# Routed experts: gates stored with the rows, one expert's row added by an accumulating gather, the other gathered and summed on VectorE

**Trace summary.** One profiled execution on the slowest core, in us unless ns is written; L12 is line 12 of the kernel. 1 busy time (PEld: TensorE's weight loads), 2 busy tenths in 40 slices (PEclk: granted clock), 3 DMA queues, 4 the chain that ended last, 5 costly groups with the idle time before them and its releaser, 6 DMA issues. The chain is left out here.

```text
span 2822.4 us, 58720 instructions
## 1 busy us (share of the span) xinstructions
PE 2414.0 (86%) x18056; PEld 1255.5 (44%) x18056; DVE 2018.8 (72%) x4416; ACT 1454.8 (52%) x1949; POOL 1004.2 (36%) x1279
## 2 busy tenths in 40 slices
PE   5739999999999999999999999988109999999950
PEld 2313343343433433433433433327108788888840
DVE  4539998998998998998998999926304544454446
ACT  3403666666666666766666766672104444444420
POOL 5613342332432432422423423332371433333026
PEclk9956999999999999999999999998559999999985
DMA  8996011011011011111111111002331211220124
GB/s 218 223 163 239 17 41 42 18 41 41 19 44 36 23 40 36 26 38 36 30 33 36 35 34 29 1 1 67 136 109 67 103 62 67 73 80 30 32 61 142
DMA packets 167838, 180.95 MB, mean 64 GB/s; under 512 B 26392, under 2 KB 150296, under 8 KB 167448
## 3 DMA queue, kind: packets, MB, share of 16 engines
q1 hardware_dynamic: 140360, 116.04, 16.4%
q10 hardware_dynamic: 16896, 29.63, 3.5%
q0 software_dynamic: 10320, 31.99, 3.3%
HBM read 115.32 MB, written 61.87 MB: 63 GB/s over the span
## 5 line engine op out<-in xcount | busy, mean ns | idle before, releaser
L765 DVE TENSOR_REDUCE part<-mx_ps 128x1 f32<-128x512 f32 (+1 forms) x2048 | 1240.6, 651 | 131.9 <-PE mx_ps L538 106.2
L709 ACT ACTIVATE prob<-sc_ps 128x1024 f32<-128x1024 f32 x1024 | 992.0, 1021 | 465.6 <-PE sc_ps L563 275.7
L538 PE MATMUL mx_ps<-kmax,qop 96*128 96x512 f16 (+3 forms) x2400 | 710.8, 349 | 49.8 <-DMA qop<-scratch_qs 45.8
L575 PE MATMUL acc<-prob,vals 128*32 128x512 f32 x4096 | 546.1, 605 | 5.9 <-POOL prob L835 5.9
L538 PEld LDWEIGHTS mx_ps<-kmax,qop 96*128 96x128 f16 x2400 | 209.7, 98 | 593.0 <-DVE part L765 330.7
L807 POOL TENSOR_SCALAR_AFFINE_SELECT prob<-prob 128x256 f32<-128x256 f32 x256 | 103.9, 406 | 1009.9 <-ACT prob L709 1009.9
L1337 PE MATMUL gu<-xh,half 128*128 128x256 f16 (+1 forms) x3744 | 397.4, 259 | 5.8 <-DVE xh L1431 5.8
L563 PE MATMUL sc_ps<-qop,kexp 97*128 97x512 f16 (+3 forms) x1280 | 360.3, 347 | 4.0 <-ACT joint L709 0.8
L1337 PEld LDWEIGHTS gu<-xh,half 128*128 128x128 f16 x3744 | 328.5, 98 | 46.6 <-issue 13.1
L1448 DVE SCALAR_TENSOR_TENSOR hid<-gu,ball,act_out 128x256 f32<-128x256 f32 (+1 forms) x312 | 140.4, 450 | 290.8 <-ACT act_out L1389 289.6
L560 PE MATMUL sc_ps<-qop,kexp 97*128 97x512 f16 (+3 forms) x1152 | 327.9, 348 | 4.6 <-ACT prob L709 4.1
(11 more groups left out here) (146 smaller groups left out, 1934.7 us busy)
## 6 DMA issues: line engine op xcount, KB each, us to landing
qop<-scratch_qs SPq DMA_DIRECT2D x480, 64.0 KB, 2.3
raw<-in_w ACTq DMA_DIRECT2D x16, 1024.0 KB, 10.7
scratch_xs<-zero POOLq DMA_DIRECT2D x23, 512.0 KB, 13.2
xin<-scratch_xs SPq DMA_DIRECT2D x41, 256.0 KB, 2.7
scratch_qs<-stg SPq DMA_DIRECT2D x16, 512.0 KB, 6.8
scratch_vs<-vst SPq DMA_DIRECT2D x32, 256.0 KB, 7.6
raw<-in_wg ACTq DMA_DIRECT2D x8, 1024.0 KB, 5.3
scratch_ys<-yout SPq DMA_DIRECT2D x29, 256.0 KB, 2.2
```

The source lines that it names most:

```text
L538: last = nc.tensor.matmul(bank[:, col:col + width], q(cls), kmax[0:NSPLIT, h, run[0] * P:run[0] * P + width], start=True, stop=True, skip_ ...
L575: last = nc.tensor.matmul(acc[32 * h:32 * h + 32, :], vals[:, key_block(c, step), h, :], prob[:, (2 * step + h // 2) % NP, h % 2, :], star ...
L709: nc.scalar.activation(into, sc_ps[:, pair, :, :], ACT.Exp, scale=SCALE).then_inc(exped, 1)
L765: nc.vector.reduce_max(into, mx_ps[:, pos % NM, 0:width], AX).then_inc(slot_free, 1)
```

**Starting point.**

| what | us |
|---|---|
| time, median of 3 runs (lowest to highest) | 2828.12 (2825.63 to 2830.33) |
| profiled execution, its own time | 2824.35 |
| its span in the trace | 2822.4 |
| PE busy | 2414.0 (86%) |
| DVE busy | 2018.8 (72%) |
| ACT busy | 1454.8 (52%) |
| POOL busy | 1004.2 (36%) |

**Reference program.**

```python
# x: (2, 2048, 256); E = 8 experts, K = 2 per token, F = 1024
x = _layernorm(x + attention(x))
probs = jax.nn.softmax(jnp.einsum('bsd,ed->bse', x, router_w), axis=-1)
token_probs, probs_idx = jax.lax.top_k(probs, K)
gates = jnp.sum(token_probs[..., None] * jax.nn.one_hot(probs_idx, E), axis=-2)
for e in range(E):
    y = jax.nn.gelu(x @ wg_w[e].T + wg_b[e], approximate=False)
    h = y * (x @ w1_w[e].T + w1_b[e])
    acc = acc + (h @ w2_w[e].T + w2_b[e]) * gates[..., e:e + 1]
out = _layernorm(x + acc)
```

**Patch.** A row of xs becomes 264 values wide: after the 256 values of x1 stand the eight gates of the token, zero but for its two experts. Each expert block loads the gates of its rows, picks the expert's own and multiplies its output by it before the store to ys. The smaller and the larger of a token's two slots are kept too. The smaller never lies in the last expert, so GpSimd issues its 32 gathers during the last expert, when the seventh expert's stores have landed, each with an add into x1. In stage_combine GpSimd gathers only the larger slot's rows, VectorE adds x1 and takes the statistics, and ScalarE writes the normalized rows. ys is set to zero from its row 0. The lines left out declare tiles and semaphores and take arguments along.

```diff
 NTOK = B * S
+XW = C + E
...
-        zero = sb("zero", [P, 4 * C], F32)
+        zero = sb("zero", [P, 4 * XW], F32)
...
             pool.wait_ge(kexp_in[3], 16 * 4)
             zeros = 0
-            for t, r0 in ((g["xs"], 0), (g["ys"], NTOK * 2)):
+            for t, r0 in ((g["xs"], 0), (g["ys"], 0)):
                 for r in range(r0, t.shape[0], P * 4):
-                    pool.dma_start(t[r:r + P * 4].rearrange("(p a) n -> p (a n)", p=P), zero[:, :]).then_inc(zeros_out, 16)
+                    pool.dma_start(t[r:r + P * 4].rearrange("(p a) n -> p (a n)", p=P), zero[:, 0:4 * t.shape[1]]
+                                   ).then_inc(zeros_out, 16)
                     zeros += 1
             def keep(tile, sign, op):
...
             link(V.reduce_sum(row[:, :], expd[:, :, :], AX))
             link(V.reciprocal(row[:, :], row[:, :]))
             link(V.tensor_tensor(probs[:, :, :], expd[:, :, :], wide(row[:, :]), ALU.mult))
+            aside(V.tensor_copy(prob_all[:, :, :], probs[:, :, :]))
             dve.wait_ge(const_in, 48)
             for k in range(2):
-                link(V.reduce_max(gates[:, k, :], probs[:, :, :], AX))
-                link(V.tensor_tensor(work[:, :, :], probs[:, :, :], wide(gates[:, k, :]), ALU.is_equal))
+                link(V.reduce_max(top[:, :], probs[:, :, :], AX))
+                link(V.tensor_tensor(work[:, :, :], probs[:, :, :], wide(top[:, :]), ALU.is_equal))
                 link(V.tensor_tensor(work[:, :, :], work[:, :, :], order[:, :, :], ALU.mult))
                 link(V.reduce_max(row[:, :], work[:, :, :], AX))
                 link(V.tensor_tensor(chosen[:, k], work[:, :, :], wide(row[:, :]), ALU.is_equal))
...
                     link(V.scalar_tensor_tensor(out=probs[:, :, :], in0=chosen[:, 0], scalar=-2.0, in1=probs[:, :, :],
                                                 op0=ALU.mult, op1=ALU.add))
             V.tensor_tensor(both[:, :, :], chosen[:, 0], chosen[:, 1], ALU.add).then_inc(hot, 1)
+            dve.wait_ge(hot, 1)
+            V.tensor_tensor(x1[:, :, C:XW], prob_all[:, :, :], both[:, :, :], ALU.mult).then_inc(placed, 1)
             dve.wait_ge(counted, 1)
             aside(V.tensor_copy(rank[:, :, :].rearrange("p t e -> p (t e)"), r_ps[:, 0, :]))
...
                                         scalar=float(P), in1=rank[:, :, :], op0=ALU.mult, op1=ALU.add))
             for k in range(2):
                 link(V.tensor_tensor(work[:, :, :], rank[:, :, :], chosen[:, k], ALU.mult))
-                link(V.reduce_sum(slotf[:, :], work[:, :, :], AX))
-                V.tensor_copy(slots[:, k, :], slotf[:, :]).then_inc(placed, 1)
-                dve.wait_ge(placed, k + 1)
+                link(V.reduce_sum(slotf[:, k, :], work[:, :, :], AX))
+                V.tensor_copy(slots[:, k, :], slotf[:, k, :]).then_inc(placed, 1)
+                dve.wait_ge(placed, k + 2)
+            for k, op in enumerate((ALU.min, ALU.max)):
+                link(V.tensor_tensor(ends[:, k, :], slotf[:, 0, :], slotf[:, 1, :], op))
+                V.tensor_copy(slots[:, 2 + k, :], ends[:, k, :]).then_inc(placed, 1)
+                dve.wait_ge(placed, k + 4)
             link(V.tensor_tensor(whole[:, :], first[:, 1], whole[:, :], ALU.add))
             aside(V.tensor_copy(bounds[:, 0:E], first[:, 1]))
...
         def _(pool):
             for k in range(2):
-                pool.wait_ge(placed, k + 1)
+                pool.wait_ge(placed, k + 2)
                 for t in range(NT):
                     pool.indirect_dma_start(out=g["xs"], out_offset=bass.IndirectOffsetOnAxis(ap=slots[:, k, t:t + 1], axis=0),
                                             in_=x1[:, t, :], in_offset=None).then_inc(sent, 16)
             pool.wait_ge(bounded, 1)
             limits["POOL"] = load_bounds(pool, bounds)
             pool.wait_ge(sent, 16 * 2 * NT)
-def stage_experts(nc, d, g, w, bounds, starts, limits_of):
+            pool.wait_ge(placed, 5)
+def stage_experts(nc, d, g, w, x1, slots, bounds, starts, limits_of):
...
                 return sp.value_load(starts[0:1, bass.ds(blk, 1)], min_val=0, max_val=units * P)
             def load_x(row):
-                sp.dma_start(xin[:, :, :], g["xs"][bass.ds(row, BLK)].rearrange("(i p) n -> p i n", p=P)
+                sp.dma_start(xin[:, :, :], g["xs"][bass.ds(row, BLK), 0:C].rearrange("(i p) n -> p i n", p=P)
                              ).then_inc(x_in, 16)
+            def load_gates(row):
+                sp.dma_start(gate_in[:, :, :], g["xs"][bass.ds(row, BLK), C:XW].rearrange("(i p) n -> p i n", p=P)
+                             ).then_inc(gates_in, 16)
             def move(blk, rows):
                 sp.wait_ge(x_turned, blk + 2)
                 load_x(first_row(blk + 2))
                 own_row = first_row(blk, UNITS - 2)
+                sp.wait_ge(gate_set, blk + 1)
+                load_gates(first_row(blk + 1))
                 sp.wait_ge(y_ready, blk + 1 + 1)
                 sp.dma_start(g["ys"][bass.ds(own_row, rows)].rearrange("(i p) n -> p i n", p=P), yout[:, 0:rows // P, :]
                              ).then_inc(y_out, 16)
             sp.dma_start(ident[:, :], d["c_ident"]).then_inc(const_in, 16)
             load_x(0)
+            load_gates(0)
             sp.dma_start(ball[:, 0], d["bg"]).then_inc(const_in, 16)
             sp.dma_start(ball[:, 1], d["b1"]).then_inc(const_in, 16)
             sp.dma_start(b2[:, :, :].rearrange("p e n -> p (e n)"), d["b2"].to_broadcast([P, E * C])).then_inc(const_in, 16)
...
             def down_product(blk, f, par, rows):
                 pe.wait_ge(h_low, blk * FT + f + 1)
                 if f == 0:
-                    pe.wait_ge(y_ready, blk + 1)
+                    pe.wait_ge(y_summed, blk + 1)
                 for i in range(rows // P):
                     for k, (wp, hp) in enumerate(HALVES):
                         last = nc.tensor.matmul(y_ps[:, i, :], hh[:, f, hp, i * P:(i + 1) * P],
...
                                                        ALU.subtract)
                 last.then_inc(w_low, 1)
+            pool.wait_ge(y_out, limits[0][E - 1] * 16 + 16)
+            pool.sem_inc(passed_w, 1)
+            for t in range(NT):
+                pool.indirect_dma_start(out=x1[:, t, 0:C], out_offset=None, in_=g["ys"],
+                                        in_offset=bass.IndirectOffsetOnAxis(ap=slots[:, 2, t:t + 1], axis=0),
+                                        compute_op=ALU.add).then_inc(lower_in, 16)
+            pool.wait_ge(lower_in, 16 * NT)
         @block.vector
         def _(dve):
             def turned_low(blk):
...
                             nc.vector.tensor_tensor(hh[:, f - 1, 1, 0:rows], hid[:, (f - 1) % 4, 0:rows],
                                                     hh[:, f - 1, 0, 0:rows], ALU.subtract).then_inc(h_low, 1)
                     turned_low(blk + 1)
+                    dve.wait_ge(gates_in, blk * 16 + 16)
+                    nc.vector.tensor_copy(gate_of[:, :, :], gate_in[:, :, e:e + 1]).then_inc(gate_set, 1)
                     dve.wait_ge(down, blk * FT + FT + 8)
+                    some = slice(0, rows // P)
+                    nc.vector.tensor_tensor(ysum[:, some, :], y_ps[:, some, :],
+                                            b2[:, e:e + 1, :].to_broadcast([P, rows // P, C]), ALU.add
+                                            ).then_inc(y_summed, 1)
+                    dve.wait_ge(gate_set, blk + 1)
+                    dve.wait_ge(y_summed, blk + 2)
                     dve.wait_ge(y_out, blk * 16 + 16)
-                    some = slice(0, rows // P)
-                    nc.vector.tensor_tensor(yout[:, some, :], y_ps[:, some, :],
-                                            b2[:, e:e + 1, :].to_broadcast([P, rows // P, C]), ALU.add
-                                            ).then_inc(y_ready, 1)
+                    for i in range(rows // P):
+                        last = nc.vector.tensor_scalar(yout[:, i, :], ysum[:, i, :], gate_of[:, i, :], None, ALU.mult)
+                    last.then_inc(y_ready, 1)
                 blocks(dve, limits, e, multiply)
-def stage_combine(nc, d, g, x1, gates, slots, out):
+def stage_combine(nc, d, g, x1, slots, out):
     with ExitStack() as ctx:
         def sb(name, shape, dt):
...
         def sem(name):
             return ctx.enter_context(nc.semaphore(name))
-        ya = sb("ya", [P, NT, C], F32)
         yb = sb("yb", [P, NT, C], F32)
+        normed_x = sb("normed_x", [P, NT, C], F32)
         stats = sb("fstats", [P, NT, 6], F32)
         agg = sb("fagg", [P, NT, 2], F32)
         dev = sb("fdev", [P, NT], F32)
         rstd = sb("frstd", [P, NT], F32)
-        got = [sem(f"f_got{i}") for i in range(B * NCH)]
+        shift = sb("fshift", [P, NT], F32)
+        higher_in = [sem(f"f_higher_in{i}") for i in range(B * NCH)]
+        summed = sem("f_summed")
         own = sem("f_own")
         spread = sem("f_spread")
         rooted = sem("f_rooted")
```

(71 more changed lines are left out.)

**Effect.** The edit saved 1.4% of the run time.

| | before | after |
|---|---|---|
| median (lowest to highest), us | 2827.43 (2825.63 to 2830.33), 4 runs | 2785.53 (2781.88 to 2798.07), 4 runs |
| ratio | | 0.9859, 95% interval 0.9832 to 0.9886 |
| span of the profiled execution, us | 2822.4 | 2796.2 |
| issue of the last block's store, us | 2724.8 | 2737.9 |
| from it to the end, us | 97.6 | 58.3 |

The kernel is faster by 42 us by the medians, or 39.9 us by the ratio (32 to 47.5 us).

A forecast was written before the change was run, and what follows sets the result against it. The prediction took GpSimd's gather issues alone to bound the kernel's end. Hidden gathers -40, last group's chain -2 and added costs +4 summed to -38 us, giving 2790 us, with a range of 2780 to 2806 us.

The forecast's parts named there:

- What bounded the end: After the last expert's output store: only GpSimd sets the pace, 1.26 us per gather, 80 us for 64; VectorE keeps up.
- The 32 hidden gathers, -40 us: During the last expert, some 78 us, GpSimd issues 32 gathers with the add, hidden at 1.26 us each: 40 us off.
- The rival: Accumulating gathers need 4 us or more: 32 take 128 us, 50 us stick out, kernel 2840 us; chance of slower 0.07.
- the risk: During the last expert: an accumulating gather reads and writes its target, so costs more than a plain one and slows the kernel.
- VectorE's share: Combination, per four tiles: add 1.2 us, statistics 2.1 us, four small steps, near 4.5 us against 5.0 us of GpSimd issues.
- The last group's chain, -2 us: End of the kernel: the last group's chain loses about 2 us.
- ScalarE's pass: Combination: normalization moves to ScalarE, four passes of about 0.45 us per group of four tiles.
- The traffic of the end, 1 to 3 us: Tail: twice the rate of DMA traffic, about 210 GB/s instead of 130, costs 1 to 3 us.
- What is added against it, +4 us in all: Costs: tail traffic 1 to 3 us, gate product 1 us, routing links and gate loads 0 to 1 us, zeros 2 us.
- The zeros: Start of attention: 22 stores of 512 KB instead of 6, about 20 us more of full DMA queues, counted as 2 us.

**Why the prediction was right, and which of its steps missed.**

The predicted time was 2790 us, within 2780 to 2806 us; 2785.5 us were measured. The cause was the predicted one: 32 of the 64 indirect gathers left the end of GpSimd's queue. From the first to the last gather after the last expert 39.9 us pass instead of 79.9 us.

**What bounded the end.** The prediction said that GpSimd alone set it, 1.26 us per gather and 80 us for 64, with VectorE waiting for rows. That holds. With all 64 gathers left after the last expert and every other part of the change made, the kernel took 2831.3 us (2829.3 us before, on the same chip; ratio 1.0013), and 97.8 us from the last store to the end against 97.6 us.

**The 32 hidden gathers, -40 us.** The end became 39.3 us shorter, from 97.6 to 58.3 us, so the size was right. The accumulating gathers were priced at the plain 1.26 us each, 40 us in all. They took 1.85 us each (1.54 us and a pause of 0.30 us), 60 us in all. From the seventh expert's last store to the last expert's there were 79 us, GpSimd was done 16 us before the latter, and the error cost nothing. The rival, 4 us each and 2840 us for the kernel, asked for more than twice that price. But the risk had the right sign: with the same accumulating gathers issued after the last expert the kernel took 2854.4 us, slower than before.

**VectorE's share.** The prediction put a group of four tiles at 4.5 us on VectorE and at 5.0 us on GpSimd, and kept GpSimd as the limit. It is: where groups lie close, an add starts 3.9 us after the one before, and VectorE waits 22 us for rows in all. What the prediction didn't price is how much of the -40 us hangs on this. With the gathers hidden (as plain ones) but the gate products and the normalization left on VectorE, a group takes 7.2 us, VectorE becomes the limit, and the kernel took 2800.5 us, ratio 0.9908. So of the 39 us at the end 26.5 us come from hiding gathers alone (97.6 to 71.1 us), and 12.8 us more from lighter VectorE work on top (71.1 to 58.3 us). With lighter work and nothing hidden, the end was no shorter (97.8 us).

**The last group's chain, -2 us.** This step failed. From the issue of the last gather to the end it is 15.3 us (2780.9 to 2796.2 us) against 14.5 us before. VectorE and ScalarE together do save about 1 us, but the last gather reaches VectorE 5.9 us after its issue instead of 3.8 us; in the kernel with the accumulating gathers after the last expert, whose end has the same form, it was 6.0 us. ScalarE's pass was set at 0.45 us; four in a row took 2.07 us, 0.52 us each.

**The traffic of the end, 1 to 3 us.** The prediction reached about 210 GB/s instead of 130 and called it twice; that is 1.6 times, and it left the moved gathers in the shorter end. Measured are 145 GB/s against 132 GB/s. The late landing of the last gather is of the size it counted, but not by its mechanism: in the last 2.8 us before the landing the 16 DMA engines were busy for 7% at 25 GB/s, as when one engine works off a backlog, mostly of output stores. What loaded that engine stays open. That this term and the last one nearly cancel, 0.8 us together, is luck in part.

**What is added against it, +4 us in all.** The terms as written, 1 to 3, 1, 0 to 1 and 2 us, add up to 4 to 7 us; the sum took the lowest. Outside the end, the kernel with all 64 gathers late is 3.7 us longer than before by its ratio (0.6 to 6.8 us). Its expert stage, from the first product to the last, is 610.2 us against 608.8 us, and 0.9 us more pass between its last scatter and its first product (18.5 against 17.6 us). In its trace the last store is issued 6.0 us later than before, but single executions of one kernel differ by more than that. The zeros, counted as 2 us, measured 1.7 us when added alone to the kernel before, with an interval of -2.3 to 5.4 us, so that term is neither confirmed nor refuted.

The parts, -39.3 us at the end and +3.7 us elsewhere, give -35.6 us; measured are -39.9 us, with an interval of -47.5 to -32 us. They agree, and the runs don't tell the parts elsewhere more closely.

**What to carry to other kernels.**

When an engine that issues indirect gathers sets the end of a kernel, move those issues under a stage where it idles, and check that their own price, not the plain one, fits: here 60 us in 79 us. Then look for the next limit at once. Halving the queue's work from 10 to 5 us per group pays in full only if the engine behind it needs less than 5 us per group, and lightening that engine first would have shown no gain. An accumulating gather costs more issue time and more DMA time than a plain one, so it belongs where nothing waits for it.

**What the runs showed of the hardware.**

**The price of the add in a gather.** DMA part of the page, first for the kernel that issues the accumulating gathers only after the last expert (2732 to 2795 us), then for the kernel that hides plain gathers of the same rows under it (2646 to 2692 us). The queue's line has packets, MB and the share of 16 engines; the issue's line has the us to landing.

```profile
q0 software_dynamic: 4608, 4.20, 48.1%
...
x<-scratch_ys,slots POOLq DMA_INDIRECT x32, 3.8
```

```profile
q0 software_dynamic: 1536, 4.20, 32.4%
...
raw<-scratch_ys,slots POOLq DMA_INDIRECT x32, 2.8
```

The same 4.20 MB take three times the packets, 0.481 x 63 = 30.3 us of all engines instead of 0.324 x 46 = 14.9 us, and a gather lands 3.8 us after its issue instead of 2.8 us. An issue holds GpSimd 1.54 us instead of 0.96 us, with the other engines busy or idle. The Trainium skill tells in "Collectives: The Full Stack", section "The bandwidth ceiling: the fold count and why AG ≠ RS ≠ AR", that the adding step of a collective reads both operands, with two read descriptors where a copy has one. If a gather with an add works alike, the doubled DMA time agrees with that; the packets, at three times, are more. No run here looks at the descriptors.

**TensorE did not mind.** Stretches of the changed kernel during the accumulating gathers, and of the kernel with plain gathers hidden (us, PE busy with count, clock, DMA share, GB/s):

```profile
2665.00:2720.00 55.00, 53.48 (x480) 1.00 0.62 101
```

```profile
2650.00:2686.00 36.00, 34.98 (x315) 1.00 0.46 134
```

PE is busy for 97% of both, and from the seventh expert's last store to the last expert's 79.2 us pass in the changed kernel, in the kernel before and in the one with all 64 gathers late.

**A stall seen once.** In the trace of the changed kernel one VectorE instruction of the first expert block holds the engine for 7.87 us, and ScalarE and TensorE wait behind it (timeline):

```profile
2114.75 15.07 POOL L1455 TENSOR_TENSOR half<-raw,half 128x256 f16<-128x256 f32 x24
...
2122.24 7.87 DVE L1495 TENSOR_TENSOR hh<-hid,hh 128x256 f16<-128x256 f32 x1
...
2130.23 1.46 PE L1381 MATMUL ye_ps<-half,hh 128*128 128x256 f16 x6 [7.56 <-DVE hh L1495]
```

In the other five traces that instruction takes 0.45 to 0.9 us. The granted clock, the mean of 2110 to 2150 us, is 0.73, where the two other kernels whose gates travel with the rows have 0.83. From 2126 to 2134 us it is 0.50, the level of 1.2 GHz, while TensorE first waits behind the stall and then works for 4 us; in those two it is 1.00 there, the level of 2.4 GHz. The stage from the first product to the last takes 619.6 us against 610.2 and 609.9 us in those two. These 9.4 us fit the 10 to 11 us by which the profiled execution exceeds the next of its kernel. What made the stall isn't shown. It ends at 2130.1 us, 0.3 us after a run of 24 GpSimd passes that, like the VectorE instruction, read two SBUF operands. That run takes 15.07 us here and 15.84 us in those two kernels, where the VectorE instructions of that line take 0.41 to 0.93 us beside it. So VectorE may have waited GpSimd's run out this once. As kernels with the same expert code lack the stall, it isn't put down to the change.
